# Feed-forward: the transposes of x and their copy, issued one step later than POOL's quantising

## The diff under test

POOL still quantises quad q in the odd step; the transposes on TensorE and the copy on ScalarE stand in the even step behind it, at the same place within the step. The transposes of h wait for as many copies of x as have been issued up to their own step. The loop of POOL and that of VectorE are as they were.

```diff
--- before.py
+++ after.py
@@ ScalarE, loop over r @@
                     if 0 <= r - 2 < PN and p == 0:
                         down_copy(r - 2)
-                    if r % 2 and q < QN:
-                        xT_copy(q)
+                    if r % 2 == 0 and 0 < q <= QN:
+                        xT_copy(q - 1)
                     if 0 <= r + 1 < PN:
                         silu(2 * r + 3)
@@ TensorE, h_transposes @@
                     n = ffn_pairs(p, r)
                     pe.wait_ge(s["fh_quant"], n + 1)
-                    need(pe, "fx_T_copied", ffn_quads(p, min((r + 1 + FILL + 1) // 2, QN)))
+                    need(pe, "fx_T_copied", ffn_quads(p, min((r + 5) // 2, QN)))
                     need(pe, "fh_T_copied", 2 * n)
@@ TensorE, loop over r @@
                     if 0 <= r - 2 < PN:
                         down_mms(r - 2)
-                    if r % 2 and q < QN:
-                        x_transposes(q, r)
+                    if r % 2 == 0 and 0 < q <= QN:
+                        x_transposes(q - 1, r)
                     if 0 <= r + 1 < PN:
                         gate_up(2 * r + 3)
```

## The computation

```python
def fp4_quant_dequant(x):                      # blocks of 16 along the last dim
    xb = x.reshape(shape[:-1] + (shape[-1] // BLOCK, BLOCK))
    scale = jnp.maximum(jnp.max(jnp.abs(xb), axis=-1, keepdims=True) / 6.0, 1e-12)
    idx = jnp.searchsorted(_MID, jnp.abs(xb / scale))
    return (_GRID[idx] * jnp.sign(xb / scale) * scale).reshape(shape)

def fp4_linear(x, w):
    return jnp.einsum('bsk,nk->bsn', fp4_quant_dequant(x), fp4_quant_dequant(w))

gate = fp4_linear(x, w_gate)                   # 128 -> 352
y = fp4_linear(x, w_up)                        # 128 -> 352
h = jax.nn.silu(gate) * y
return fp4_linear(h, w_down)                   # 352 -> 128
...
x = x + _L0_ffn_ref(_layernorm(x, axis=-1), L0_ffn_w_gate, L0_ffn_w_up, L0_ffn_w_down)
```

## Where the time went without the edit

| what | value |
|---|---|
| time, median of 3 runs | 938.81 us (938.22 to 940.07) |
| profiled execution: its own time, its span | 946.1 us, 944.4 us |
| PE busy | 647.7 us (69%) |
| DVE busy | 517.8 us (55%) |
| ACT busy | 331.6 us (35%) |
| POOL busy | 315.4 us (33%) |
| chain that ended last, by engine | PE 44%, DVE 24%, issue 11%, POOL 11%, ACT 9% |

### Profiler output for the unedited kernel

The page is one execution under the profiler, slowest core; times in us unless marked ns, Lnnn a source line. Parts: engine busy times, 40 slices in busy tenths (PEclk is TensorE's granted clock), DMA queues, the critical chain, the costliest instruction groups (busy, mean ns, idle before and its releaser), DMA issues.

```text
span 944.4 us, 14051 instructions
## 1 busy us (share of the span) xinstructions
PE 647.7 (69%) x5231; PEld 457.9 (48%) x5231; DVE 517.8 (55%) x1030; ACT 331.6 (35%) x571; POOL 315.4 (33%) x408
## 2 busy tenths in 40 slices
PE   2468878886766769546656763898998935666565
PEld 1458856664333349424434452455555623344444
DVE  7435643331895876444566452566666733555543
ACT  2221113333341421145555431333334343545442
POOL 6610000000000003334466665355556333344443
PEclk9568989999797889768888766799999966888878
DMA  9200000000000000000000000000000000000000
GB/s 266 58 1 1 1 0 1 1 0 1 2 0 1 1 0 1 0 1 0 1 1 1 0 1 0 1 1 2 1 2 1 1 1 0 12 11 12 15 20 23
DMA packets 13676, 10.48 MB, mean 11 GB/s; under 512 B 1398, under 2 KB 12598, under 8 KB 13492
## 3 DMA queue, kind: packets, MB, share of 16 engines
q1 hardware_dynamic: 13620, 9.73, 3.7%
HBM read 7.63 MB, written 2.10 MB: 10 GB/s over the span
## 4 chain that ended last, share of the span: by engine, by line
PE 44%; DVE 24%; issue 11%; POOL 11%; ACT 9%; ACTq 0%; DMA 0%; DVEq 0%; POOLq 0%
PE ps L1099 5%; PE ps L1185 4%; PE ps L1319 4%; PE ps L1214 3%; PE ps L1126 3%; POOL arena L272 3%; PE ps L1256 2%; PE ps L1338 2%; DVE ps L878 2%; DVE hblk L882 2%; DVE r L793 2%; ACT hoff L579 2%; PE ps L1235 2%; PE ps L1227 2%; ACT hsquare L576 2%
## 5 line engine op out<-in xcount | busy, mean ns | idle before, releaser
L896 DVE TENSOR_TENSOR arena<-ps,hoff 128x704 f32<-128x704 f32 x32 | 28.5, 892 | 111.7 <-ACT hoff L579 111.7
L1227 PE MATMUL ps<-eye,arena 128*128 128x128 f32 x64 | 17.8, 434 | 92.0 <-POOL arena L265 83.1
L1237 PE MATMUL ps<-wguT,arena 128*128 128x352 f32 x128 | 61.4, 568 | 12.1 <-DVE arena L896 12.0
L1185 PE MATMUL ps<-G,xw 128*126 128x512 f32 x72 | 47.3, 810 | 30.1 <-ACT xw L499 22.4
L327 POOL TENSOR_TENSOR ln<-mv,lnc 128x4 f32<-128x4 f32 x64 | 12.9, 201 | 156.7 <-DVE mv L673 156.7
L1256 PEld LDWEIGHTS ps<-wdT,arena 128*128 128x128 f32 (+1 forms) x384 | 51.6, 211 | 23.9 <-ACT arena L554 22.1
L1256 PE MATMUL ps<-wdT,arena 128*128 128x128 f32 (+1 forms) x384 | 56.7, 303 | 8.7 <-ACT arena L554 8.6
L1235 PE MATMUL ps<-wguT,arena 128*128 128x352 f32 x128 | 61.6, 569 | 1.5 <-ACT arena L541 1.4
L346 POOL MEMSET early<- 128x2560 f32 x2 | 4.5, 2232 | 174.0 <-PE ps L1170 163.6
L375 POOL TENSOR_SCALAR_AFFINE_SELECT arena<-arena 128x1024 f32<-128x1024 f32 x32 | 35.0, 1093 | 77.5 <-ACT arena L630 77.5
L1248 PE MATMUL ps<-eye,arena 128*128 128x128 f32 (+1 forms) x192 | 35.1, 331 | 35.5 <-POOL arena L275 35.5
(11 more groups left out here) (194 smaller groups left out, 1587.8 us busy)
## 6 DMA issues: line engine op xcount, KB each, us to landing
X<-in_x SPq DMA_DIRECT2D x8, 256.0 KB, 4.3
out<-X SPq DMA_DIRECT2D x8, 256.0 KB, 2.3
wqkv<-in_wqkv SPq DMA_DIRECT2D x1, 1024.0 KB
band<-in_band SPq DMA_DIRECT2D x1, 897.8 KB
early<-in_wfc SPq DMA_DIRECT2D x1, 512.0 KB
kI<-in_scaled_eye SPq DMA_DIRECT2D x1, 192.0 KB
wattn<-in_wattn SPq DMA_DIRECT2D x1, 192.0 KB, 7.1
S<-in_wd SPq DMA_DIRECT2D x1, 176.0 KB, 3.5
```

Of the source, the lines that this page charges most:

```text
L1185: last = mm(ps[0:WI, w, :], xw[:, w * WO:w * WO + WI], G1[:, b, :], start=True, stop=True)
L1227: last = tp(ps[:, T_BANK, k * P:(k + 1) * P], xquant[:, k, :], eye[:, :])
L1237: mm(up_banks(r)[:, t % 2, :], x, wguT[:, F:2 * F], start=True, stop=True).then_inc(s["f_up"], 1)
```

## On the chip

Run time went down by 8.7%.

| | before | after |
|---|---|---|
| time, median of 4 runs each | 938.51 us (937.98 to 940.07) | 857.53 us (851.85 to 860.6) |
| ratio | | 0.9128, 95% interval 0.9077 to 0.9179 |
| profiled execution, time and span | 946.1, 944.4 us | 851.85, 850.1 us |
| PE, DVE, ACT, POOL busy | 647.7, 517.8, 331.6, 315.4 us | 613.8, 517.2, 332.2, 315.6 us |

The account below looks back on a forecast made before the run. In steps with hidden-side work beside an x quad, a chain through all engines, not a full TensorE or VectorE, was taken to set the pace; savings of 70 - 6 + 13 = 77 us gave about 861 us, range 849 to 877.

Parts of the forecast that it names:

- Odd steps: Odd steps holding an x quad: without the wait at the copy VectorE's move comes 5.8 us earlier, 12 times, 70 us.
- Even steps: Even steps: four transposes and the 0.60 us copy move in ahead of the second silu, losing 0.5 us each, 6 us.
- Filling: While a pass fills: next quad's normalisation and squares no longer queue behind a waiting copy, 6.5 us a pass, 13 in both.
- The other side: Even steps: copy waits behind down matmuls, POOL still late; nothing saved, some 0.7 us added 16 times, 950 us; slower: 0.02.

## Looking back

### Why the prediction was right

The forecast was 861 us, between 849 and 877; the kernel took 857.53, and 853.77 in a second comparison. In what follows a step is one turn of the loop that all engines walk. In each step a pair of tiles of h is worked on: TensorE's gate and up matmuls, ScalarE's silu, VectorE's ratio, ScalarE's square and offset, and VectorE's move, from which to which a step is measured; an odd step also ends a quad of four tiles of x. The feed-forward is computed in two passes of such steps.

The main cause is the one that was named: in every odd step POOL quantised first the pair of h and then the quad of x, and until it was through, TensorE stood at the transposes of x and ScalarE at the copy behind them. Each issues its work in the fixed order of the program, so what VectorE's chain on h needed from them, the second gate and silu and the offset, stood behind that wait. Three measurements show it:

- The wait before the copy went from 94.7 us to 15.2, the wait of VectorE's move for the offset from 111.7 to 35.2, and the twelve odd steps that hold a quad from 12.9 us each to 6.3 or 7.1.
- With only ScalarE's wait for POOL put back into the changed kernel, and the transposes and copy left one step later, the odd steps rose to 10.6 us and the kernel took 921.3 us: 66 of the 89 us saved in the two passes were gone.
- With only POOL's order turned round in the kernel before, so that x is ready 2.9 us sooner, each odd step was 2.85 us shorter (three of the twelve 3.9), and the kernel took 902.7 us, against 940.5 beside it. The time follows POOL's end of x almost one for one, as it must if that is what the chain waits for.

One link of the chain was not in the prediction, which put the delay of h down to the copy alone. In the kernel before, the copy was over at 841.21, and the silu behind it waited 0.58 us more, for the gate matmul that stood behind the transposes on TensorE:

```profile
839.46 1.11 PE L1227 MATMUL ps<-eye,arena 128*128 128x128 f32 x4 [4.94 <-POOL arena L265]
...
840.36 1.38 PE L1235 MATMUL ps<-wguT,arena 128*128 128x352 f32 x2
...
841.78 0.46 ACT L547 ACTIVATE arena<-ps 128x352 f32<-128x352 f32 x1 [0.58 <-PE ps L1235]
```

So it was in all twelve odd steps. ScalarE's wait alone is enough to lose most of the gain, as the second measurement shows, but in the kernel before it was TensorE's queue that ended last: by these rows (an estimate, no run tried it) the silu would have started no sooner with the copy alone out of its way. The change freed both queues at once.

The terms of the forecast, one by one:

- **Odd steps: 12 x 5.8 = 70 us forecast, 75.6 measured.** The mechanism was right, the size was off in the first pass. The 5.8 was read in an odd step of the second pass and held for both. In the second pass five of the six steps saved 5.86 and one 6.6. In the first all saved 6.6, because there VectorE has no residual between the maxima and the ratio: move to ratio is 3.7 us in the first pass (455.15 to 458.86 before) and 4.5 in the second (830.89 to 835.35), so more of the same wait was idle time. Reading one odd step of each pass would have given it.
- **Even steps: 6 us of loss forecast, 1.0 measured.** This step of the sum failed. It put 0.5 us a step for four transposes and a copy of 0.60 us against a gap of 0.67, and did not say how it came by the 0.5. The transposes come directly behind the down matmuls there, at the full clock, and take 0.60 us and not the 1.11 of the old place; the square still waits 0.18 to 0.23 us for VectorE. Two even steps of the first pass grew, by 0.8 and 0.2 us, and none of the second. The room is small: at a granted clock of 0.79 such a step took 8.66 us instead of 7.38.
- **Filling: 13 us forecast for both passes, 12.9 measured** (24.3 to 17.4 and 24.3 to 18.3 us from the first square of x to the first move of h). The next normalisation no longer stands behind the first copy, nor the first silus behind the second.
- **The other side, a wait that merely moves one step on (950 us),** did not come: in an even step of the first pass POOL ends x at 440.7, and TensorE comes to the transposes at 442.3 with no wait for it. POOL's residual and moments fit into the room there as well.

Both misses lie on the same side, so the measured terms add up to 87.5 us, against 77 forecast; the medians fell by 81 in the first comparison and by 87 in the second. That the first is within 4 us of the forecast is in part luck; that both lie in the range is not.

TensorE's clock is a part of the gain and not its main cause. In the first pass the granted clock went from 0.78 to 0.94, and in the second from 0.80 to 0.91. With filler matmuls inside the old wait, and nothing else changed, the transposes took 0.66 us instead of 1.12, an odd step was 1.0 us shorter, and the kernel took 929.3 us against 940.4 (one execution in four took 942.3). That is about an eighth of the gain. In the Trainium skill, "TensorE: Matmul & The Clock Gate", section "What's actually happening", says that the throttled state is the default and that activity releases it; the trace agrees, with four transposes in 1.12 us behind 4.94 us of idling (granted clock 0.50, the level of 1.2 GHz), and in 0.60 behind the down matmuls (granted clock 1.00, 2.4 GHz).

A later place in the same step did not do. With transposes and copy at the end of the same odd step the kernel took 917.4 us: the odd steps of the first pass fell to 6.3 us, but the transposes of h, which share the bank, then stood behind POOL's x and the copy, and its even steps rose from 7.3 to between 11.1 and 12.6 us. Issued one step later, they come behind these transposes of h, and x is ready by then.

What stays open: the first comparison gave 81 us and the second 87. Four executions of the changed kernel spread over 8.8 us in the first and 3.8 in the second; the kernel before spread over 2.1 in the first, but over 8.7 in seven executions of another, so a wide spread is not the change's alone. Even steps that depend on TensorE's clock are seen in a trace (8.66 against 7.38 us), but that they make this spread is argued, not shown. Nor was a wait put back on TensorE alone, so how the loss divides between the two queues is not separated.

### What to carry to other kernels

Where engines walk one software pipeline in fixed orders, look for the instruction that consumes a result of the same step's slowest producer and ask what stands behind it in the same queue, on each engine that waits for that producer: the whole wait can be charged to work that was ready. Issue it one step later, where the producer has long ended, and check three things in the rows: that the consumer's own consumer still gets it in time, that nothing else now waits in a shared buffer, and that the queue it joins has a gap as long as the work. Read the size of the gain from one step of every variant of the loop, and price moved matmuls at the clock of the place to which they go.

### What the runs showed of the hardware

- A stop of TensorE costs beyond itself. Behind an idle stretch of 4.94 us four transposes took 1.11 us and the gate and up matmuls 2.6, at a granted clock of 0.50; behind busy stretches 0.60 and 1.4, at 1.00. Filler of 3.74 us inside the wait brought this back, worth 1.0 us a step.
- The extra time can surface in another step: with ScalarE's wait put back, the twelve down matmuls of the following even step took 2.93 us instead of 1.60, and eleven of the twelve even steps grew, by 0.6 to 2.7 us.
- A float32 matmul of 128x128 issued once shows as two MATMUL records of about 0.115 us each at the high clock (34 issued, 68 records, 7.76 us); filler sized by single records ran twice as long as meant.
